# Leaving out TensorE's filling matmuls between the first transposes and the first weighing

## The diff under test

The list of TensorE's steps keeps its first word, `warm8`. The words `warm4` (after the first transposes), `warm3`, `warm1`, `warm1` (among the first scores) and `warm2` (between scores 10 and 11) are left out: 11 of 19 filling matmuls. The first weighing waits for as many fillers as the list has. All other steps keep their order and places; the remaining lines of the list are only broken anew.

```diff
 PE_STEPS = spelled("""
-    warm8 xT0.0:3 xT1.0:0 warm4 q0.0:3 k0.0:1 q1.0:2 k1.0:3 v0.0:0 xT0.1:3 xT1.1:1 s0.0:2 s1.0:0 warm3 s2.0:2 warm1
-    s3.0:0 warm1 s4.0:2 q0.1:3 s5.0:1 v0.1:0 s6.0:2 mT0.0:3 s7.0:1 k0.1:0 s8.0:2 q1.1:3 s9.0:1 k1.1:2 st0.0:0
-    s10.0:1 warm2 s11.0:0 st1.0:1 s12.0:2 st2.0:1 s13.0:0 av0.0 s14.0:2 st3.0:1 mT1.0:3 s15.0:0 st4.0:1 s16.0:2
...
+    warm8 xT0.0:3 xT1.0:0 q0.0:3 k0.0:1 q1.0:2 k1.0:3 v0.0:0 xT0.1:3 xT1.1:1 s0.0:2 s1.0:0 s2.0:2 s3.0:0 s4.0:2
+    q0.1:3 s5.0:1 v0.1:0 s6.0:2 mT0.0:3 s7.0:1 k0.1:0 s8.0:2 q1.1:3 s9.0:1 k1.1:2 st0.0:0 s10.0:1 s11.0:0 st1.0:1
...
```

More of the change, by code:

```diff
@@ L74 @@
 PE_STEPS = spelled("""
-    warm8 xT0.0:3 xT1.0:0 warm4 q0.0:3 k0.0:1 q1.0:2 k1.0:3 v0.0:0 xT0.1:3 xT1.1:1 s0.0:2 s1.0:0 warm3 s2.0:2 warm1
-    s3.0:0 warm1 s4.0:2 q0.1:3 s5.0:1 v0.1:0 s6.0:2 mT0.0:3 s7.0:1 k0.1:0 s8.0:2 q1.1:3 s9.0:1 k1.1:2 st0.0:0
-    s10.0:1 warm2 s11.0:0 st1.0:1 s12.0:2 st2.0:1 s13.0:0 av0.0 s14.0:2 st3.0:1 mT1.0:3 s15.0:0 st4.0:1 s16.0:2
-    av1.0 s17.0:0 st5.0:1 s18.0:2 av2.0 s19.0:1 st6.0:0 s20.0:2 mT2.0:3 st7.0:1 s21.0:0 o0.0:3 s22.0:2 st8.0:1 av3.0
-    st9.0:0 s23.0:1 st10.0:2 s0.1:0 av4.0 s1.1:1 st11.0:2 mT3.0:3 s2.1:0 st12.0:2 s3.1:1 av5.0 s4.1:0 st13.0:2
@@ L80 @@
[L80 to L89, removed]
@@ L90 @@
-    Down7.1 F11.1 Down8.1 F12.1 Down9.1 F13.1 Down10.1 F14.1 Down11.1 F15.1 Down12.1 F16.1 Down13.1 F17.1 Down14.1
-    Down15.1 Down16.1 Down17.1
+    warm8 xT0.0:3 xT1.0:0 q0.0:3 k0.0:1 q1.0:2 k1.0:3 v0.0:0 xT0.1:3 xT1.1:1 s0.0:2 s1.0:0 s2.0:2 s3.0:0 s4.0:2
+    q0.1:3 s5.0:1 v0.1:0 s6.0:2 mT0.0:3 s7.0:1 k0.1:0 s8.0:2 q1.1:3 s9.0:1 k1.1:2 st0.0:0 s10.0:1 s11.0:0 st1.0:1
+    s12.0:2 st2.0:1 s13.0:0 av0.0 s14.0:2 st3.0:1 mT1.0:3 s15.0:0 st4.0:1 s16.0:2 av1.0 s17.0:0 st5.0:1 s18.0:2
+    av2.0 s19.0:1 st6.0:0 s20.0:2 mT2.0:3 st7.0:1 s21.0:0 o0.0:3 s22.0:2 st8.0:1 av3.0 st9.0:0 s23.0:1 st10.0:2
@@ new lines @@
+    s0.1:0 av4.0 s1.1:1 st11.0:2 mT3.0:3 s2.1:0 st12.0:2 s3.1:1 av5.0 s4.1:0 st13.0:2 s5.1:1 o1.0:3 st14.0:0 s6.1:2
+    av6.0 st15.0:0 s7.1:1 mT0.1:3 st16.0:0 s8.1:2 av7.0 s9.1:1 st17.0:0 s10.1:2 s11.1:1 st18.0:0 av8.0 s12.1:2
+    st19.0:0 s13.1:1 mT1.1:3 st20.0:0 s14.1:2 av9.0 s15.1:1 st21.0:0 o2.0:3 s16.1:2 st22.0:1 av10.0 st23.0:0 s17.1:1
+    st0.1:2 s18.1:0 av11.0 s19.1:1 st1.1:2 s20.1:0 mT2.1:3 s21.1:1 st2.1:2 av0.1 st3.1:0 s22.1:2 st4.1:1 o3.0:3
+    st5.1:0 av1.1 s23.1:2 st6.1:1 oT0.0:0 st7.1:2 av2.1 st8.1:1 mT3.1:3 st9.1:2 wo0.0:0 st10.1:1 av3.1 st11.1:2
@@ new lines @@
+    av4.1 st12.1:0 o0.1:3 st13.1:1 av5.1 st14.1:2 st15.1:0 st16.1:1 o1.1:3 av6.1 st17.1:2 av7.1 st18.1:0 st19.1:1
+    av8.1 hT0.0:2 st20.1:0 av9.1 st21.1:1 o2.1:3 st22.1:0 lT0.0:2 st23.1:1 av10.1 logit0.0:3 av11.1 o3.1:3 F0.0
+    gT0.0:1 F1.0 oT0.1:1 F2.0 F3.0 Down0.0 wo0.1:1 Down1.0 F4.0 Down2.0 F5.0 Down3.0 F6.0 Down4.0 F7.0 Down5.0 F8.0
+    Down6.0 F9.0 hT0.1:1 F10.0 Down7.0 F11.0 lT0.1:1 F12.0 Down8.0 logit0.1:1 Down9.0 F13.0 Down10.0 F14.0 Down11.0
+    F15.0 gT0.1:1 Down12.0 F16.0 Down13.0 F17.0 Down14.0 F0.1 Down15.0 F1.1 Down16.0 F2.1 Down17.0 F3.1 Down0.1 F4.1
@@ L92 @@
+    Down1.1 F5.1 Down2.1 F6.1 Down3.1 F7.1 Down4.1 F8.1 Down5.1 F9.1 Down6.1 F10.1 Down7.1 F11.1 Down8.1 F12.1
+    Down9.1 F13.1 Down10.1 F14.1 Down11.1 F15.1 Down12.1 F16.1 Down13.1 F17.1 Down14.1 Down15.1 Down16.1 Down17.1
 """)
```

## The program it belongs to

```python
h = L0_tok_ref(log_dt, inv_A_real, A_imag, B_ri, x, 256)      # state-space kernel, 256 rows
h = concatenate([h, txt], axis=1)                             # (16, 384, 256)
h = h + attn(layernorm(h))                                    # 16 heads of 16, softmax, Wo, layer norm
h = h + ffn(layernorm(h))                                     # 2 shared + 16 routed experts, top 4
...
x = x + pos_encoding
Q, K, V = x @ Wq.T + bq, x @ Wk.T + bk, x @ Wv.T + bv
attn = softmax(Q K^T * scale)
out = (attn @ V) @ Wo.T + bo
```

## Baseline

| what | value |
|---|---|
| median of 3 executions | 258.38 us (257.79 to 258.47) |
| profiled execution, its own time | 257.45 us |
| its span, slowest core (core 3) | 255.7 us |
| spans of cores 0 to 7 | 252.1, 254.9, 252.8, 255.7, 252.1, 255.1, 251.9, 254.5 us |
| mean granted TensorE clock, cores 0 to 7 | 1.0, 1.0, 0.997, 0.991, 0.997, 1.0, 0.998, 1.0 |
| busy share, core 3: PE, DVE, ACT, POOL | 70%, 69%, 50%, 35% |
| chain that ended last: PE, DVE, ACT | 51%, 9%, 4% |

### One profiled run, no edit

One profiled execution on the slowest core, in us unless ns is written; L12 is line 12 of the kernel. 1 busy time (PEld: TensorE's weight loads), 2 busy tenths in 40 slices (PEclk: granted clock), 3 DMA queues, 4 the chain that ended last, 5 costly groups with the idle time before them and its releaser, 6 DMA issues.

```text
span 255.7 us, 4557 instructions; the slowest of 8 cores (251.9 to 255.7 us)
## 1 busy us (share of the span) xinstructions
PE 178.7 (70%) x1689; PEld 137.2 (54%) x1689; DVE 176.7 (69%) x424; ACT 128.6 (50%) x191; POOL 88.5 (35%) x90
## 2 busy tenths in 40 slices
PE   0000000333279998899889998896999999999993
PEld 0000000332259575344333633496998999999993
DVE  2999999999979889999998395425765431322321
ACT  5200089700255964576677778742345754444440
POOL 5000000000099951655551011033554454444441
PEclk9999999999999999999999999999799999999999
DMA  3999400000003508000000000016213022331101
GB/s 93 243 338 339 151 0 0 3 3 3 3 1 145 224 4 338 35 2 4 3 6 2 4 0 0 1 31 212 75 62 112 14 106 85 123 122 65 63 0 62
DMA packets 8181, 19.65 MB, mean 77 GB/s; under 512 B 1152, under 2 KB 4960, under 8 KB 7776
## 3 DMA queue, kind: packets, MB, share of 16 engines
q1 hardware_dynamic: 7648, 18.81, 21.6%
q10 hardware_dynamic: 512, 0.56, 1.0%
HBM read 13.72 MB, written 0.84 MB: 57 GB/s over the span
## 4 chain that ended last, share of the span: by engine, by line
PE 51%; DVE 9%; ACT 4%; DMA 3%; POOL 2%; issue 2%; DVEq 0%; ACTq 0%
PE ring L1055 8%; PE ring L999 7%; PE ring L1000 7%; PE ring L1001 6%; PE av_ps L1072 5%; ACT probs L715 3%; PE side L999 3%; DVE m_neg L876 3%; PE side L1000 3%; PE side L1001 3%; DMA gates<-gate_dram 2%; PE av_ps L1000 2%; PE av_ps L1001 2%; PE av_ps L999 2%; DMA gate_dram<-gate_t 1%
## 5 line engine op out<-in xcount | busy, mean ns | idle before, releaser
L945 POOL TENSOR_TENSOR act_l<-gated,act_h 128x384 fp32r<-128x384 f32 x36 | 36.9, 1027 | 55.1 <-ACT act_h L668 55.0
L764 DVE TENSOR_TENSOR gated<-gated,gates 128x384 f32<-128x384 f32 x32 | 19.7, 618 | 40.6 <-ACT gated L657 35.1
L497 PE MATMUL kps<-ZR,GR 128*32 128x32 f32 x256 | 7.3, 242 | 57.8 <-DVE mark L468 57.8
L876 DVE TENSOR_REDUCE m_neg<-ring 128x2 f32<-128x768 f32 x48 | 44.3, 952 | 3.5 <-PE ring L1055 2.5
L715 ACT ACTIVATE probs<-ring 128x768 f32<-128x768 f32 x48 | 37.9, 809 | 15.0 <-PE ring L1055 11.1
L497 PEld LDWEIGHTS kps<-ZR,GR 128*32 128x32 f32 x256 | 6.8, 155 | 58.2 <-issue 48.1
L1055 PE MATMUL ring<-QK 64*128 64x384 f32 x192 | 33.9, 408 | 4.5 <-ACT probs L715 2.5
L999 PE MATMUL ring<-dn_h,act_h 128*128 128x256 f32 x108 | 31.1, 288 | 2.1 <-POOL act_l L945 2.1
L1055 PEld LDWEIGHTS ring<-QK 64*128 64x128 f32 x192 | 16.3, 184 | 28.6 <-issue 12.7
L668 ACT ACTIVATE act_h<-gated 128x384 fp32r<-128x384 f32 x36 | 18.8, 523 | 25.3 <-DVE gated L764 24.0
L1000 PE MATMUL ring<-dn_l,act_h 128*128 128x256 f32 x108 | 30.8, 285 | 0.0
(11 more groups left out here) (209 smaller groups left out, 445.1 us busy)
## 6 DMA issues: line engine op xcount, KB each, us to landing
gates<-gate_dram SPq DMA_DIRECT2D x16, 384.0 KB, 3.5
up_raw<-in_w_up SPq DMA_DIRECT2D x1, 2304.0 KB, 17.9
dn_raw<-in_w_down SPq DMA_DIRECT2D x1, 2304.0 KB, 23.7
QK<-qk_h SPq DMA_DIRECT2D x8, 192.0 KB, 2.4
QK<-qk_h SPq DMA_DIRECT2D x4, 384.0 KB, 2.7
QK<-qk_l SPq DMA_DIRECT2D x8, 192.0 KB, 2.4
ws_raw<-in_w_small SPq DMA_DIRECT2D x1, 1040.0 KB, 11.3
out<-h SPq DMA_DIRECT2D x2, 384.0 KB, 2.5
```

What stands on the lines that cost most here:

```text
L764: dve.tensor_tensor(gated[:, u % 3, :], gated[:, u % 3, :], gates[at % GATE_RING][:, q % 2, :], ALU.mult) \
L876: read(dve.tensor_reduce(m_neg[b][:, n // NT // PART, n % NT, :, n // NT % PART], psum(what, n, b).rearrange("p (e n) -> p e n", e=2)[:, : ...
L945: pool.tensor_tensor(act_l[:, u % 3, :], gated[:, u % 3, :], act_h[:, u % 3, :].bitcast(f32), ALU.subtract).then_inc(lo_done, 1)
```

## On the chip

Run time went up by 3.0%.

The changed kernel took 266.08 us (median of 4 executions, 265.35 to 266.59) against 258.43 us (257.79 to 258.68) for the kernel before: a ratio of 1.0298, 95% interval 1.0272 to 1.0324, so 7.65 us slower. The profiled execution took 265.35 us; its slowest core, again core 3, spans 263.1 us against 255.7 us.

What follows compares the result with a forecast made beforehand. The prediction took TensorE to be waiting, not short of time, where the change acts; 258.4 us plus 1.4 us (1.8 for half speed less 0.4 for the earlier start) gave 259.8, shaded to 259.5 us, range 257.9 to 262.0.

Steps and rivals of the forecast that it cites:

- The fillers' own time is worth nothing: Fillers after the first transposes and among the scores: they lie in TensorE's waits, so their own time is about 0.0 us.
- projections start at half speed on the late cores: 24 projection matmuls after the first transposes: all slow would cost 3.6 us, half of them, the middle case, 1.8 us.
- the earlier start: First projections on the late cores: without the four fillers they start earlier, a gain of 0.4 us.
- The credit: First projections on the late cores: 0.4 us gained by starting earlier, set against the 1.8 us.
- the last shading to 259.5 us: Whole kernel: 259.8 us lowered to 259.5, since the first transposes may hold the clock up alone.
- the late cores' 1.4 us: First projections on the late cores: half speed less the earlier start, +1.4 us, all on the chain.
- The strongest way to the other side: First projections: clock rises as early as before, late cores keep 0.4 us: 257.9 us, or 257.5 if a later throttle is spared.
- the one priced place: First projections behind the four fillers, on the late cores: the only place given a clock cost, +1.4 us net.

## Looking back

### Why the prediction was wrong

The main cause of the measured 7.65 us is TensorE's clock. It stays at half speed in the first projections (with the four fillers behind the first transposes out and no collision, 2.2 us) and falls twice more among the scores (with the seven fillers there out alone, 3.6 us). A collision of VectorE and GpSimd, which the late projections set off, adds about 2.7 us. The prediction named the first projections only, and so forecast 259.5 us where 266.08 were measured.

- **The fillers' own time is worth nothing (said: 0.0 us, since they stand in waits).** Right as far as it goes: the first projection starts at 77.1 us with and without them, on the mean of eight cores. But from "they lie in waits" it went on to treat the seven fillers among the scores as worthless, giving them no term for the clock, and that is the step that failed. Taking out those seven alone cost 3.6 us (261.95 against 258.31 us). On core 3 TensorE is then busy for 1.87 of the 4 us from 85 to 89 us, where it had been busy for 3.63, and the granted clock falls to 0.50 within or right behind that stretch; all eight cores fell there and once more near 101 to 109 us. Much of the price is paid by dense matmuls behind the thin stretch: those of the second entry's q start 0.32 us apart instead of 0.17. The Trainium skill's page "TensorE: Matmul & The Clock Gate", section "HAM oscillation — how this bites in real kernels", describes such falls for kernels that wait between bursts and ties them to long idle gaps. That the clock falls between bursts agrees; the idle time did not have to be one long gap here, for core 3 fell behind waits of 1.17, 0.42 and 0.39 us between pairs of scores.

- **Without the four fillers, projections start at half speed on the late cores, those whose first transposes ran at half speed (said: 1.8 us, less 0.4 us for the earlier start, 1.4 us in all).** The mechanism was right and its size near: with the four out and GpSimd's sums moved out of the way, the kernel took 260.28 against 258.09 us, 2.2 us more, and the 24 projection matmuls and v end 1.9 us later in the changed kernel (85.6 against 83.7 us). Matmuls of 384 columns step by 0.32 us until about 81 us and by 0.17 us from then on. The credit was smaller than said: the late cores began the projections 2.80 us behind the start of these transposes instead of 3.04, so 0.24 us for 0.4. And it was not only the late cores that paid: the transposes did not hold the clock up alone, as the last shading to 259.5 us supposed. Core 0 of the changed kernel ran them at full speed, in 0.55 us, and was granted 0.50 from 77 to 79 us. The sum also laid the late cores' 1.4 us on the time of the whole kernel, though the slowest core of the trace before (255.7 us) was not one of them (255.1 us at most).

- **What a late projection does to the other engines (not in the prediction).** VectorE's encoding of the second entry stands behind the projections' low parts. Coming 1.9 us later it met GpSimd's sums with row_b and took 4.02 us instead of 1.27 on core 3, 3.5 to 4.0 us on the others; TensorE then sat idle for 2.28 us ahead of the second transposes, 1.3 to 1.8 us on the others. With GpSimd's sums moved behind it, at the same lateness, it took 1.27 us again and the changed kernel went from a ratio of 1.0298 to 1.0211, 2.2 us. With only the four fillers out the same move was worth 2.7 us by the ratios (1.0195 to 1.0092). On the kernel before it was worth nothing (1.0004). The Trainium skill's page "SBUF — State Buffer", section "Who interferes with whom", states that a VectorE instruction with two SBUF inputs contends with a GpSimd instruction that reads SBUF, not with one that only writes it. The traces agree on both halves: beside GpSimd's memset of QK (79.55 to 82.28 us) the encoding took 1.27 us in the kernel before, beside its sums (tensor_tensor instructions) 4.02 us in the changed one.

- **The strongest way to the other side (said: the clock rises as early as before and the late cores keep their 0.4 us, 257.9 us; 258.4 less 0.4 is 258.0).** Of this only 0.24 us was seen, at the start of the projections, and the executions of the changed kernel all lay at 265.35 us or more. The range ended at 262.0 us, because it was drawn around the one priced place.

The sum as the runs have it, by ratios (1% is 2.6 us; by ratio the first part is 2.4 us, by the difference of medians the 2.2 us above): half speed in the first projections 0.9% or 2.4 us, the meeting of VectorE and GpSimd with the idle stretch behind it 1.0% or 2.7 us, the scores' falls 1.35% or 3.5 us. Together they make 8.6 us, where all at once cost 7.7 us (2.98%). The parts may overlap, but this is not shown: their intervals (1.0150 to 1.0240 for the first two together, 1.0105 to 1.0166 for the third) allow anything from 2.55% to 4.06% for the sum. What all of it hangs on is the fillers' array time: with the eleven fillers in place, but 32 instead of 512 columns wide, the kernel took 266.31 us against 258.09.

One thing more fits, but was not tested by itself: the time is that of the slowest of eight cores, and each core's falls come at their own moments. In the changed kernel with GpSimd's sums moved, two cores had no fall among the scores, with eight fillers only, and spanned 254.7 and 254.4 us, while another, which had falls, spanned 261.6 us and set the time. Not all of that distance comes from the missing fillers: of the 6.9 us between 254.7 and 261.6 us, 3.9 stand at the first gelu (168.1 against 172.0 us), and behind it the slowest core had one more fall, granted 0.83 in 180 to 190 us. Such a late fall also stands in the kernel before, where its slowest core was granted 0.91 in 170 to 190 us.

### What to carry to other kernels

A matmul that stands in a wait costs nothing, but that does not say that leaving it out costs nothing: look at how thinly TensorE is used in that stretch without it and at the dense work behind, which here ran at half speed when the clock had fallen. When a change delays one engine's step, look on the other engines' timelines for what will now run beside it; here a delay of 1.9 us grew by as much again because two elementwise steps with two SBUF inputs met. With eight cores price the core that sets the time, not the mean one.

### What was not expected of the hardware

- The granted clock fell behind stretches in which no single wait of TensorE was longer than 1.20 us (1.17 us on core 3): with the seven fillers among the scores left out, core 3's TensorE did 1.87 us of work in pieces between 85 and 89 us, and on all eight cores the clock fell within or right behind that stretch. What would have held it was not measured, and the waits alone do not decide: in the changed kernel with GpSimd's sums moved, two cores waited 1.17, 0.42 and 0.42 us at these scores, and on one of them the clock fell while on the other it stayed at 1.00.
- The record of the granted clock can read 1.00 while matmuls run at half speed: on core 3 of the changed kernel it reads 1.00 for 77 to 81 us, while matmuls of 384 columns are 0.32 us apart. The Trainium skill's page "TensorE: Matmul & The Clock Gate", section "Seeing it yourself", warns against trusting each such record fully, and this trace agrees: the durations decide.
- Elementwise steps of two engines that ran beside each other did not share the loss evenly. On core 3 GpSimd's first sum started 0.12 us ahead of VectorE's encoding and kept its 1.84 us, and the next two went from 1.69 to 2.05 us, while VectorE's three steps went from 1.27 to 4.02 us. On core 0, where VectorE started 0.05 us first, GpSimd's first sum took 2.15 us and the encoding 3.49.
